# Local attention: four places for the turned rotary products, and projections issued ahead of the preceding chunk's sum of squares

**Profile.** One profiled execution on the slowest core, in us unless ns is written; L12 is line 12 of the kernel. 1 busy time (PEld: TensorE's weight loads), 2 busy tenths in 40 slices (PEclk: granted clock), 3 DMA queues, 4 the chain that ended last, 5 costly groups with the idle time before them and its releaser, 6 DMA issues. The chain is left out here.

```text
span 2482.7 us, 31166 instructions
## 1 busy us (share of the span) xinstructions
PE 1928.5 (78%) x11373; PEld 1097.1 (44%) x11378; DVE 1649.3 (66%) x3698; ACT 1035.8 (42%) x1618; POOL 592.6 (24%) x520
## 2 busy tenths in 40 slices
PE   4788887888797777799998867669866665699972
PEld 2553544546363232367776655545532221234331
DVE  5665757575666454453637898994469988985566
ACT  1226555564644343343333223233245345425561
POOL 0003323242330010000001543530025634721000
PEclk8888998989897688799999778766667877879965
DMA  4002112030302000000000000000000000000000
GB/s 159 1 1 57 43 44 55 17 82 7 92 1 89 1 1 1 1 22 1 1 1 1 1 1 1 1 1 1 1 0 1 0 0 0 0 1 1 1 5 13
DMA packets 19224, 43.78 MB, mean 18 GB/s; under 512 B 5323, under 2 KB 7935, under 8 KB 18175
## 3 DMA queue, kind: packets, MB, share of 16 engines
q1 hardware_dynamic: 19071, 41.78, 6.0%
HBM read 16.59 MB, written 1.05 MB: 7 GB/s over the span
## 5 line engine op out<-in xcount | busy, mean ns | idle before, releaser
L2265 PE MATMUL lane_banks<-l_attn_lane_hc,base 128*128 128x512 f32 x256 | 176.6, 806 | 111.4 <-DVE l_attn_lane_hc L2418 111.1
L2343 POOL TENSOR_TENSOR l_attn_lane_u<-l_attn_lane_xp,l_attn_lane_bn 128x512 f32<-128x512 f32 x128 | 182.1, 1449 | 190.4 <-ACT l_attn_lane_bn L2318 190.4
L2409 DVE TENSOR_TENSOR_SCAN l_attn_lane_h<-l_attn_lane_da,l_attn_lane_u 128x512 f32<-128x512 f32 x128 | 187.7, 1501 | 5.4 <-ACT l_attn_lane_da L2326 3.2
L595 POOL TENSOR_SCALAR lane_next_rstd<-lane_next_mv 128x4 f32<-128x4 f32 x48 | 12.9, 270 | 729.0 <-DVE lane_next_mv L572 729.0
L1644 ACT ACTIVATE l_ffn_lane_hT<-lane_banks,weights 128x512 f32<-128x512 f32 x128 | 87.9, 688 | 144.5 <-PE lane_banks L1598 144.1
L1448 ACT ACTIVATE l_attn_lane_ex<-lane_banks 128x768 f32<-128x768 f32 (+3 forms) x128 | 87.0, 703 | 138.1 <-PE lane_banks L1406 137.9
L2265 PEld LDWEIGHTS lane_banks<-l_attn_lane_hc,base 128*128 128x128 f32 x256 | 58.2, 249 | 189.3 <-DVE l_attn_lane_hc L2418 146.8
L1690 DVE SCALAR_TENSOR_TENSOR l_ffn_lane_eo<-lane_banks,l_ffn_lane_sel,l_ffn_lane_eo 128x128 f32<-128x128 f32 x224 | 63.0, 344 | 97.2 <-PE lane_banks L1620 96.4
L1620 PEld LDWEIGHTS lane_banks<-weights,l_ffn_lane_hT 128*128 128x128 f32 x1024 | 119.8, 192 | 15.8 <-issue 12.2
L1620 PE MATMUL lane_banks<-weights,l_ffn_lane_hT 128*128 128x128 f32 x1024 | 122.6, 276 | 0.9 <-DVE l_ffn_lane_eo L1690 0.9
L2318 ACT ACTIVATE l_attn_lane_bn<-lane_banks 128x512 f32<-128x512 f32 x64 | 37.9, 594 | 195.9 <-PE lane_banks L2259 192.9
(11 more groups left out here) (531 smaller groups left out, 4700.8 us busy)
## 6 DMA issues: line engine op xcount, KB each, us to landing
f_attn_lane_work<-f_attn_lane_work SPq DMA_DIRECT2D x256, 64.0 KB, 2.0
weights<-packed SPq DMA_DIRECT2D x1, 4564.5 KB, 19.8
f_attn_lane_vb<-f_attn_lane_va SPq DMA_DIRECT2D x8, 512.0 KB, 4.5
f_attn_lane_vb<-f_attn_lane_va SPq DMA_DIRECT2D x8, 384.0 KB, 5.8
weights<-packed SPq DMA_DIRECT2D x1, 2320.0 KB, 8.4
weights<-packed SPq DMA_DIRECT2D x1, 2091.0 KB, 13.6
out<-x SPq DMA_DIRECT2D x4, 256.0 KB, 2.2
weights<-packed SPq DMA_DIRECT2D x1, 897.0 KB, 9.5
```

The source lines that it names most:

```text
L2265: pe.matmul(ps(2 + c), w("ident"), hc[:, c, :], start=(n == 1), stop=(n == NS)).then_inc(*s.up("state_added"))
L2343: g.tensor_tensor(u[:, i % 3, :], dtx[:, c, :], bn[:, n % 2, :], ALU.mult).then_inc(*s.up("u_ready"))
L2409: v.tensor_tensor_scan(h[:, c, :], da[:, i % 3, :], u[:, i % 3, :], 0.0, ALU.mult, ALU.add).then_inc(*s.up("scanned"))
```

**Starting point.**

| what | value |
|---|---|
| time, median of 3 runs | 2488.93 us |
| the profiled execution's own time | 2484.5 us |
| its span in the profile | 2482.7 us |
| granted TensorE clock, mean share of full speed | 0.824 |
| PE, DVE, ACT, POOL busy | 78%, 66%, 42%, 24% |
| the four pairs of local attention | from about 203 to 735 us of the span |

**Task.**

```python
def _layer(x, wqkv, qs, ksc, wo, lg, lb, w1, b1, w2, b2):   # run twice (DEPTH = 2)
    h = shift_token(x)
    q, k, v = jnp.split(h @ wqkv, 3, axis=-1)
    q, k, v = (to_heads(q), to_heads(k), to_heads(v))        # 8 heads of 64
    q = l2norm(q) * qs
    k = l2norm(k) * ksc
    q, k = rotary_xpos(q, k)       # q*cos*scale + rotate_half(q)*sin*scale; k with 1/scale
    o = local_attention(q, k, v)   # windows of 64, each sees itself and the one before
    x = x + o.transpose(0, 2, 1, 3).reshape(b, n, INNER) @ wo
...
def rotate_half(x):
    x1, x2 = jnp.split(x, 2, axis=-1)
    return jnp.concatenate([-x2, x1], axis=-1)
```

**Patch.** A lane gets four places for the turned products: the one before, and three rows of `vb`, which are not written otherwise until the values are copied there. Each place has its own semaphore. The transfers of chunk n wait for the addition of chunk n - 4 in place of n - 1. The transfers into `vb` at the end wait in addition for the last addition. On TensorE the projection of chunk n is issued after the sum of squares of chunk n - 2 in place of n - 1. The planner, unchanged, makes its order from the new pieces.

```diff
--- before.py
+++ after.py
@@ -943,7 +943,10 @@
     rden = sb("rden", [P, W, HB])
 
     work = sb("work", [P, 12 * T])
-    sq, turned = work[:, 0:T], work[:, T:2 * T]
+    sq = work[:, 0:T]
+
+    turned = [work[:, T:2 * T], vb[:, 1, :], vb[:, 2, :], vb[:, 3, :]]
+    TURNS = len(turned)
     t2 = work[:, 2 * T:4 * T].rearrange("p (i t) -> p i t", i=2)
     rn = work[:, 4 * T:12 * T].rearrange("p (n t) -> p n t", n=2 * HB)
     a = work[:, 0:3 * T].rearrange("p (i b k) -> p i b k", i=3, b=HB)
@@ -986,13 +989,14 @@
         pe.wait_ge(*s.at("hT_ready", 2))
         tokens = {"k": hT[:, :].rearrange("p (t h k) -> p h t k", t=NT, h=2), "q": hT[:, :]}
         for n, (k, hb) in enumerate(chunk):
-            if n >= 1:
-                yield from norms(n - 1)
+            if n >= 2:
+                yield from norms(n - 2)
             yield
             if n >= 2:
                 pe.wait_ge(*s.at("projection_read", 2 * (n - 1)))
             pe.matmul(ps(n % 2), w(f"f0_w{k}{l}", tile(hb).start, tile(hb).stop), tokens[k], start=True, stop=True)\
               .then_inc(*s.up("projected"))
+        yield from norms(C - 2)
         yield from norms(C - 1)
         for t in range(NT):
             yield from values(t)
@@ -1126,8 +1130,8 @@
         for n in range(C):
             yield
             g.wait_ge(*s.at("projection_read", 2 * n + 1))
-            g.wait_ge(*s.landed("turned", 4 * (n + 1)))
-            g.tensor_tensor(projected(n), projected(n), turned, ALU.add).then_inc(*s.up("rotated"))
+            g.wait_ge(*s.landed(f"turned{n % TURNS}", 4 * (n // TURNS + 1)))
+            g.tensor_tensor(projected(n), projected(n), turned[n % TURNS], ALU.add).then_inc(*s.up("rotated"))
         for i in range(W + 1):
             if i >= 1:
                 j = i - 1
@@ -1157,7 +1161,7 @@
                                     op0=ALU.mult, op1=ALU.mult).then_inc(*s.up("projection_read"))
             yield
             if n >= 2:
-                v_.wait_ge(*s.landed("turned", 4 * (n - 1)))
+                v_.wait_ge(*s.landed(f"turned{(n - 2) % TURNS}", 4 * ((n - 2) // TURNS + 1)))
             v_.scalar_tensor_tensor(out=t2[:, n % 2, :], in0=ps(n % 2), scalar=w(f"f0_{k}g{l}"), in1=w(f"rot_{k}s"),
                                     op0=ALU.mult, op1=ALU.mult).then_inc(*s.up("projection_read"))
             if n >= HB + 2:
@@ -1193,13 +1197,14 @@
         for n in range(C):
             yield
             sp.wait_ge(*s.at("projection_read", 2 * n + 2))
-            if n >= 1:
-                sp.wait_ge(*s.at("rotated", n))
+            if n >= TURNS:
+                sp.wait_ge(*s.at("rotated", n - TURNS + 1))
             for i in range(4):
-                sp.dma_start(turned[32 * (i ^ 1):32 * (i ^ 1) + 32, :], t2[32 * i:32 * i + 32, n % 2, :]).then_inc(*s.lands("turned"))
+                sp.dma_start(turned[n % TURNS][32 * (i ^ 1):32 * (i ^ 1) + 32, :], t2[32 * i:32 * i + 32, n % 2, :]).then_inc(*s.lands(f"turned{n % TURNS}"))
         yield
         sp.wait_ge(*s.at("va_ready", NT))
         sp.wait_ge(*s.at("vb_cleared", 1))
+        sp.wait_ge(*s.at("rotated", C))
         sp.dma_start(vb[0:64, :, :], va[0:64, :, :]).then_inc(*s.lands("vb_ready"))
         sp.dma_start(vb[64:P, 1:NT, :], va[64:P, 0:NT - 1, :]).then_inc(*s.lands("vb_ready"))
```

**Estimate beforehand.** The prediction took the rotary transfer stream, limited by SyncE's issuing and the single place's waits, to set the pace. Two thirds of 35.2 us of waits, 24 us, would go: 2488.9 - 24 = 2465 us, range 2442 to 2487 us.

**Outcome.** Run time went down by 1.5%.

The kernel after took 2450.14 us (median of 4 runs, 2446.55 to 2457.79) against 2490.15 us for the kernel before on the same chip: a ratio of 0.9848, with a 95% interval of 0.9818 to 0.9878, or about 38 us less (the two medians are 40.0 us apart). The profiled executions have spans of 2445.1 us and, before, 2482.7 us: 37.6 us less.

The account below looks back on a forecast made before the run.

Parts of the forecast that it names:

- the waits for the single place: SyncE's queue: a chunk's transfers wait for the previous ones' landing and GpSimd's addition; 35.2 us over four pairs, all removed.
- the sum: Whole kernel: 2488.9 us less 24 us, at about 6 us a pair from removed waits, gives 2465 us.
- two thirds of them, 24 us: Ends of the four pairs: about two thirds of the removed waits arrive there, 6 us a pair, 24 us in all.
- the 8.7 us in which the queue wasn't issuing: First pair, SyncE's queue: 44.09 us less 35.4 us of issuing, matched to 8.8 us a pair of addition waits.
- the stream can give back at most 35.2 us: Rotary transfers, four pairs: removing the waits for additions saves at most 35.2 us; issuing stays 37.8 us a pair.
- earlier projections only help: TensorE: earlier projections only let it start the next chunk sooner; nothing else of weight changes; no separate size given.
- strongest way to a slower kernel: Both lanes: replanning puts one lane's wait ahead of the other's ready work; costs 36 us, giving 2501 us; slower: chance 0.10.

**Why the prediction was right on the direction and wrong on the cause.**

**The main cause.** Most of the 38 us come from the new merge of the two lanes, not from what the changed code saves by itself. The planner that merges the lanes into one fixed order for each engine saw other dependences and made another order. Each part of the change was run in the merge of the kernel before and in a merge planned for it. As ratios to the kernel before, with 95% intervals:

| code | merge of the kernel before | merge planned for the code |
|---|---|---|
| four places alone | 0.9950 (0.9933 to 0.9967) | 0.9858 (0.9841 to 0.9874) |
| earlier projections alone | 1.0038 (1.0025 to 1.0052) | 0.9902 (0.9878 to 0.9925) |
| both, the whole change | 1.0003 (0.9992 to 1.0013) | 0.9848 (0.9818 to 0.9878) |

Along a row the engines run the same code with the same waits, and only the order differs: it is worth about 23, 34 and 39 us. The whole change in the old merge took 2487.47 us, no less than the kernel before: there the looser waits by themselves saved 12.5 us, and the earlier projections cost 9 us by themselves and 13 us on top of the looser waits.

**Right: the direction, and that the waits for the single place exist and go.** The forecast was 2465 us in 2442 to 2487 us, and 2450.14 us lies in it. That is in part luck: the mechanism that the sum was made of gave 12.5 us of its 24 us, and the rest of the gain came from an order that the sum didn't contain. The queue's 35.2 us of waits for GpSimd's additions between chunks vanished. They have a part in the gain: with the single place's wait put back, and the new order of all engines kept, the kernel took 2463.37 us, about 13 us more than without it. Earlier projections alone, planned anew, gained about 25 us with 29.7 us of these waits still in the queue.

**Wrong: that these waits are the limit and that two thirds of them, 24 us, reach the end.** With four places and the old order on every engine the gain was 12.5 us (0.9950), half of that estimate. The forecast took a wait that ends last in the queue for time on the path. It also put everything but these waits at nothing, but the change adds one, ahead of the copies of the values: 22.1 us in the old order, 13.1 us in the new. And it read the 8.7 us in which the queue wasn't issuing in the first pair as these waits, since 35.2 us over four pairs give 8.8 us. In that pair they were next to nothing (1.1 + 0.7 us in the trace before), and it still became 9.8 us shorter (133.0 to 123.2 us); the third pair, with 18.3 us of them, became 7.3 us shorter.

**Wrong: that the stream can give back at most 35.2 us.** The pairs became 36.2 us shorter and the kernel 38 us faster while the queue still had 13.1 us of a new wait, ahead of the copies of the values. The bound counted only one wait of one queue. Other losses of the old order were outside it: 20.8 us of the 36.2 lie ahead of the first window's exponential, 16.4 us among the windows.

**Wrong: that earlier projections only help.** The forecast said that they let TensorE start the next chunk sooner. In the old merge they cost 0.38% (2495.26 us): the sums of squares came one place later, and ScalarE, in an order made for the old sequence, waited for them (31.8 us before, 57.2 us with that edit alone). With the merge planned anew the same edit gained about 25 us.

**Right cause named, wrong sign.** The forecast's strongest way to a slower kernel was that the planner reorders both lanes and puts a wait of one lane ahead of ready work of the other. That is what moves the time here, but the kernel before had it already. In its first pair SyncE stood at the faster lane's copies of values (the queue waited 5.7 us there) with the slower lane's last four rotary issues behind them, issued from 258.62 us; GpSimd's addition followed at 265.06 us, VectorE's scaling at 266.43 us, and the faster lane's second exponential, behind it in VectorE's order, came 8.2 us after the first. That gap of 8.2 us stayed with four places in the old order and with the whole change in the old merge, and went to 3.6 us in the new merge. Putting only these copies behind the other lane's transfers gave 10 us to the kernel before (0.9959) and nothing on top of four places (0.9961 against 0.9950), since it shortened the first pair by 6.0 us and lengthened the third by 7.1 us. So the merge as a whole is shown as the cause; how its 38 us are shared among the engines' orders stays open.

The Trainium skill, in "Perfetto Trace Analysis", section "Sequencer Loop", describes a sequencer as reading the next instruction and an engine's instruction as waiting in its queue for its semaphores. This case's trace agrees: VectorE did nothing for 4.26 us at one lane's scaling.

**What to carry to other kernels.**

Where a program merges independent streams into fixed orders, a loosened dependence acts twice, in the running kernel and in the order that is planned from it, and the two must be measured apart: keep the old order with the new waits, and the new order with the old waits. Here the looser waits alone were worth 12.5 us in the old order, the whole change there 0, and in the new order 38 us. When a queue's waits in a trace look like the limit, look in each engine's order for what stands behind them, because work of another stream that waits there costs as much and is booked under another name.

**What was not expected of the hardware.**

Four issues take longer than a landing: they are 4 x 0.59 = 2.4 us of SyncE's queue, and a transfer lands 2.0 us after its issue. With the places no longer in the way, the first pair of the kernel after issued 16 transfers in 10.09 us, 2.5 us a chunk. The Trainium skill, in "DMA: Bandwidth & Descriptors", section "Issuing engines are not separate DMA queues", calls the sequencer's time to initiate a transfer usually small beside the transfer itself. For these transfers of 64 KB it is 0.59 us beside 2.0 us to the landing, three tenths, which is not small, and the measurement decides. Right behind the two copies into vb (512 and 384 KB) four such issues took 4.91 us instead of 2.4 us.

TensorE's clock was higher in the new order. In the stretch of the four pairs its matmuls, 3362 before and 3361 after, were busy for 452.4 us at a mean granted clock of 0.92 before, and for 433.2 us at 0.95 after. Among the first pair's windows the clock went from 0.92 before, with the 8.2 us stall in them, to 1.00, the higher of its two levels, after; among the third pair's it went the other way, from 1.00 to 0.92. In the whole change in the old merge the pairs had 0.94 too, without any gain. How much of the gain is the clock's own was not tried apart.
